# Top-k attention: masks read their exponentials from PSUM, context products move to the selection, turns go by halves

## The chip, the cores and the metric

One core of a Trainium2 chip runs the whole program. The metric is device time in microseconds (us) of one execution; lower is better. Of each version several executions are timed, and one more is recorded by the profiler.

## The reference: what is computed

The program is a chain of seven blocks on 512 tokens. The change is inside one part of one block, an attention of 512 queries over 8192 keys with 4 heads of width 32, in which each query keeps its 32 largest scores:

```python
scores = einsum('bthd,bghd->bhtg', Q, K) / sqrt(DH)      # 4 heads, 512 x 8192, fp32
topv, topi = top_k(scores, 32)
probs = softmax(topv)
attn = zeros_like(scores).at[..., topi].set(probs)
attn_mean = attn.mean(over heads)
c_t = attn_mean @ (x_vision @ Wv)
```

The kernel multiplies `attn_mean` by the 8192 x 384 matrix `x_vision` first (this is the "context product") and by `Wv` in a later function.

## The kernel before

`topk_context` works on one query tile of 128 rows at a time (`tt`, NT = 4 tiles) and in it on one head at a time (`h`, KH = 4). A tile and head is a round; there are 16. A row of 8192 scores is cut into NG = 8 groups of GW = 1024 columns. All matmuls are in fp32.

- TensorE, `scores`: two matmuls of 512 columns (contraction 65 rows) put a group's scores into PSUM banks 0 and 1 or 2 and 3, so two groups can wait there. `turn`: eight 128x128 transposes of the summed attention `acc` into banks 4 and 5. `times_context(k)`: four matmuls of 384 columns, accumulated in bank 6; there are 16 of them (k) per tile, four in each head's round.
- ScalarE, `out_scores`: copies a group's scores to SBUF (`S`). `exponent`: exp of 1024 columns of `S` into one of two SBUF buffers `e`. `out_turned`: copies a turn from PSUM to SBUF (`accT`).
- VectorE, `select`: from the candidates (`cand`) it finds the 32nd largest score of each row; a chain of small instructions, after which ScalarE works out the softmax shift. `mask(h, g)`: one instruction, (S >= threshold) * exp. For head 0 it writes to `acc`, for heads 1 to 3 over `e`. `candidates(r + 1, g)`: four MAX8 instructions of 256 columns on the next round's scores.
- GpSimd adds the masked `e` of heads 1 to 3 to `acc` (L1638).
- SyncE loads keys (`load_keys`, 2048 columns = two groups each) and context (`load_ctx`, 512 rows each), two buffers for either. It waits in order for the scores and then the context product that free a buffer.

Each engine has its order written out by hand, and semaphores join them. While VectorE masks round r, group after group, TensorE and ScalarE make the scores of round r + 1: group g of `S` can be overwritten once it has been masked, VectorE then takes the candidates of the new group. When the last candidates are there, VectorE selects for round r + 1, and the other engines can do little else than what is left in their queues. In this order TensorE makes, for heads 1 to 3, two groups of scores and then one context product, four times; for head 0 of a tile (while VectorE masks head 3 of the tile before) it also turns group g - 2 of the finished `acc` after each group of scores, and a context product follows each pair. The contexts of tile tt's program turn are those of the tile before; the first tile's are of a zeroed `acc`, and the last tile's turns and contexts stand behind the loop.

Of the kernel before, what the change touches and what calls it, by code (L numbers as in the profile page):

```python
# [16 lines left out]
P = 128  # L17
# [1413 lines left out]
def topk_context(nc, io, keys_dram, qz, ident, ca):  # L1431
# [9 lines left out]
    with Phase(nc, "tk") as ph:  # L1441
# [7 lines left out]
        e = [ph.sb(f"e{u}", [P, GW]) for u in range(2)]  # L1449
# [24 lines left out]
        PT = KH * NPC  # L1474
        ctxn = io["ctxN"]

        @block.sync
        def _(sp):
# [10 lines left out]
            with sp.Fori(0, NT) as tt:  # L1489
                for k in range(PT):  # L1490
                    sp.wait_ge(s_done, PT * 2 * tt + 2 * k + 2)
                    load_keys((k + 2) % PT)
                    sp.wait_ge(ca_done, PT * tt + k + 1)
                    load_ctx((k + 2) % PT)
# [7 lines left out]
        def _(pe):  # L1502
            def scores(tt, h, g):
                n = NG * (KH * tt + h) + g
                k = h * NPC + g // 2
                if g % 2 == 0:
                    pe.wait_ge(keys_loaded[k % 2], 16 * (PT // 2 * tt + k // 2 + 1))
                pe.wait_ge(s_out, n + 1)
                for i in range(2):
                    ins = pe.matmul(ps[:, 2 * (g % 2) + i, :], qs[:, h, :],  # L1510
                                    kb[k % 2][:, (g % 2) * GW + i * 512:(g % 2) * GW + (i + 1) * 512],
                                    start=True, stop=True)
                ins.then_inc(s_done, 1)

            def turn(tt, g):

                pe.wait_ge(added, (KH - 1) * NG * tt + g + 1)
                pe.wait_ge(accT_ready, NG * tt + g)
                for i in range(GW // P):
                    ins = pe.transpose(ps[:, 4 + i // 4, (i % 4) * P:(i % 4 + 1) * P],  # L1520
                                       acc[:, (g * 8 + i) * P:(g * 8 + i + 1) * P], ident[:, :])
                ins.then_inc(turned, 1)

            def times_context(tt, k):
                pe.wait_ge(ctx_loaded[k % 2], 16 * (PT // 2 * tt + k // 2 + 1))
                pe.wait_ge(accT_ready, NG * tt + k // 2 + 1)
                if k == 0:
                    pe.wait_ge(ca_out, tt)
                for i in range(4):
                    ins = pe.matmul(ps[:, 6, 0:DV], accT[:, 4 * k + i, :], cn[k % 2][:, i, :],  # L1530
# [1242 lines left out]
```

## Time and profile before

| | us |
|---|---|
| median of 3 executions | 4304.62 (4303.05 to 4311.92) |
| the profiled execution, its own time | 4293.4 |
| its span, first to last instruction | 4291.7 |
| TensorE busy in the span | 3493.5 (81%) |
| VectorE busy | 2848.6 (66%) |
| ScalarE busy | 2087.4 (49%) |
| GpSimd busy | 425.1 (10%) |

The function that is changed runs from about 2296 to 3025 us of the span. TensorE is recorded as two instructions for each of these fp32 matmuls and as one for a transpose, so a group of scores is x4, a whole turn x8, and a context product x8. The granted clock of TensorE stands as a share of full speed, 0.50 or 1.00 (1.2 or 2.4 GHz) or a mean of the two. An engine is idle before an instruction either because something releases it late (the releaser is named) or because of its own queue ("issue").

### The profile page before, as it was taken

The numbers are of one execution on the slowest core, as the hardware profiler recorded it, in microseconds if no ns is written. First come the engines' busy times: TensorE is split into PE (matmuls) and PEld (weight loads), VectorE is DVE, ScalarE is ACT, GpSimd is POOL, SyncE is SP. The second block draws the span as 40 slices with busy tenths as digits, with TensorE's granted clock in tenths as the row PEclk, the third lists the DMA queues.
The fourth block names the chain that finished last, engine by engine and source line by source line (L and its number), as shares of the span: only waits on it lengthen the run. The fifth ranks groups of instructions, "written<-read, shape, count | busy, mean of one in ns | idle before, by whom it ended". The sixth has DMA issues, their size and how long they took to land. (4 is left out here: it accounts for less than half of the span.)

```text
span 4291.7 us, 70714 instructions
## 1 busy us (share of the span) xinstructions
PE 3493.5 (81%) x24768; PEld 2012.7 (47%) x24768; DVE 2848.6 (66%) x3785; ACT 2087.4 (49%) x2459; POOL 425.1 (10%) x162
## 2 busy tenths in 40 slices
PE   0578999999999999997447788785877899898887
PEld 0455656565656565654223344343333465444443
DVE  8928787878787878874452777784331233368897
ACT  5417676767676767763323445452000032156565
POOL 0000000000000000000001423432000000033332
PEclk6579999999999999998678787787989956899998
DMA  3324040313131222210226454453420200377775
GB/s 137 134 84 142 13 130 21 121 32 110 47 95 56 86 69 73 91 51 22 91 79 183 127 155 123 118 154 102 160 91 10 81 0 0 120 274 254 252 256 205
DMA packets 140078, 466.76 MB, mean 109 GB/s; under 512 B 15531, under 2 KB 36523, under 8 KB 134219
## 3 DMA queue, kind: packets, MB, share of 16 engines
q1 hardware_dynamic: 138574, 460.26, 32.0%
q0 software_dynamic: 1344, 4.26, 0.4%
q8 instruction: 114, 1.87, 0.2%
q14 instruction: 46, 0.38, 0.0%
HBM read 424.56 MB, written 19.99 MB: 104 GB/s over the span
## 5 line engine op out<-in xcount | busy, mean ns | idle before, releaser
L706 DVE TENSOR_TENSOR xh_prob_low<-xh_prob 128x1024 bf16<-128x1024 f32 x512 | 626.7, 1226 | 196.5 <-ACT xh_prob L599 196.4
L599 ACT ACTIVATE xh_prob<-xh_ps 128x1024 f32<-128x1024 f32 x512 | 523.3, 1023 | 285.2 <-PE xh_ps L504 259.9
L501 PE MATMUL xh_ps<-xh_v_parts,xh_prob 128*128 (+1 forms) x4096 | 422.0, 220 | 0.3 <-DVE xh_prob_low L706 0.3
L489 PE MATMUL xh_ps<-xh_q_high,xh_k_parts 128*128 128x512 bf16 x1024 | 398.3, 389 | 13.2 <-ACT xh_q_low_max L592 11.5
L504 PE MATMUL xh_ps<-xh_v_parts,xh_prob_low 128*128 (+1 forms) x4096 | 409.0, 192 | 0.0
L491 PE MATMUL xh_ps<-xh_q_low_max,xh_k_high_one 128*128 128x512 bf16 x1024 | 397.8, 388 | 0.0
L501 PEld LDWEIGHTS xh_ps<-xh_v_parts,xh_prob 128*128 128x128 bf16 x4096 | 367.9, 97 | 57.1 <-DVE xh_prob_low L706 0.4
L1510 PE MATMUL tk_ps<-tk_keys,tk_qs 65*128 65x512 f32 x512 | 287.1, 704 | 126.8 <-ACT tk_scores L1561 106.9
L575 ACT CAST xh_prob<-xh_ps 128x1024 bf16<-128x1024 f32 x384 | 375.9, 1015 | 26.7 <-PE xh_ps L480 21.9
L504 PEld LDWEIGHTS xh_ps<-xh_v_parts,xh_prob_low 128*128 128x128 bf16 x4096 | 362.1, 98 | 56.6
L442 PE MATMUL xh_ps<-xh_ctx,x_wk 128*128 128x512 bf16 x1152 | 282.6, 392 | 50.9 <-issue 27.5
L457 PEld LDWEIGHTS xh_ps<-x_wv,xh_ctx 128*128 128x128 bf16 x4608 | 270.6, 101 | 57.6 <-issue 55.9
L457 PE MATMUL xh_ps<-x_wv,xh_ctx 128*128 (+1 forms) x4608 | 292.0, 224 | 0.0
L1638 POOL TENSOR_TENSOR tk_acc<-tk_acc,tk_e 128x1024 f32<-128x1024 f32 x96 | 237.0, 2473 | 411.2 <-DVE tk_e L1704 411.2
L2661 POOL TENSOR_TENSOR moe_wd_parts<-moe_wd,moe_wd_parts 128x2048 bf16<-128x2048 f32 x40 | 163.6, 4107 | 1149.4 <-ACT moe_wd_parts L2500 1149.4
L675 DVE TENSOR_TENSOR xh_prob<-xh_prob 128x1024 bf16<-128x1024 bf16 x360 | 245.8, 689 | 27.3 <-ACT xh_prob L575 16.0
L1530 PE MATMUL tk_ps<-tk_ctx,tk_accT 128*128 128x384 f32 x640 | 239.8, 521 | 10.8 <-DMA tk_ctx<-ctxN 10.7
L1704 DVE SCALAR_TENSOR_TENSOR tk_e<-tk_scores,tk_small,tk_e 128x1024 f32<-128x1024 f32 x96 | 196.5, 2057 | 68.8 <-ACT tk_e L1580 68.2
L1510 PEld LDWEIGHTS tk_ps<-tk_keys,tk_qs 65*128 65x128 f32 x512 | 108.4, 220 | 267.2 <-ACT tk_scores L1561 133.8
L442 PEld LDWEIGHTS xh_ps<-xh_ctx,x_wk 128*128 (+1 forms) x1152 | 105.7, 100 | 220.3 <-DVE xh_k_parts L653 57.0
L1650 DVE MAX8 tk_cand<-tk_scores 128x8 f32<-128x256 f32 x512 | 178.5, 410 | 41.0 <-ACT tk_scores L1561 40.2
L666 DVE TENSOR_REDUCE xh_tmax<-xh_ps 128x2 f32<-128x1024 f32 x128 | 157.0, 1227 | 59.0 <-PE xh_ps L480 58.2
(470 smaller groups left out, 5605.8 us busy)
## 6 DMA issues: line engine op xcount, KB each, us to landing
xh_ctx<-ctx_parts SPq DMA_DIRECT2D x130, 768.0 KB, 4.3
tk_ctx<-ctxN SPq DMA_DIRECT2D x80, 768.0 KB, 4.3
moe_wg<-E_rg SPq DMA_DIRECT2D x22, 2048.0 KB, 7.8
moe_wu<-E_ru SPq DMA_DIRECT2D x22, 2048.0 KB, 7.8
moe_wd<-E_rd SPq DMA_DIRECT2D x22, 2048.0 KB, 8.4
tk_keys<-topk_keys SPq DMA_DIRECT2D x66, 520.0 KB
xh_k_high_one<-xh_k_parts SPq DMA_DIRECT2D x256, 64.0 KB, 2.0
ssm_context<-ctxT SPq DMA_DIRECT2D x16, 768.0 KB, 5.3
```

Of the source, the lines that this page charges most:

```text
L442: ins = pe.matmul(ps[:, 0, :], wk[:, w, c, bass.ds(pr * P, P)], ctxb[u][:, a, c, :], start=(c == 0 and a + w == 0), stop=(c == VC - 1 and ...
L457: ins = pe.matmul(ps[:, v_bank(b), g * P:(g + 1) * P], ctxb[b % 2][:, a, c, g * P:(g + 1) * P], wv[:, w, c, bass.ds(pr * P, P)], start=(c ...
L489: pe.matmul(ps[:, 2 + 2 * (u % 2) + h, :], k1[h][:, bass.ds(gt * P, P)], q1[h][:, :], start=True, stop=False)
L491: ins = pe.matmul(ps[:, 2 + 2 * (u % 2) + h, :], k2[h][:, bass.ds(gt * P, P)], q2[h][:, :], start=False, stop=True)
L501: pe.matmul(ps[:, b, at:at + 2 * XE + 1], phigh[u][:, h, t * P:(t + 1) * P], vv[:, gt, h, 0:2 * XE + 1], start=(first and at == 0), stop=F ...
L504: ins = pe.matmul(ps[:, b, at + XE:at + 2 * XE + 1], plow[u][:, h, t * P:(t + 1) * P], vv[:, gt, h, XE:2 * XE + 1], start=False, stop=last ...
L575: act.copy((rcopy if b else runner)[g - 1], ps[:, bank:bank + 2, :]).then_inc(rough_copied, 1)
L599: act.activation(prob[u][:, :, :], ps[:, 2 + 2 * (u % 2):4 + 2 * (u % 2), :], ACT.Exp, scale=XSCALE).then_inc(p_ready, 1)
L675: dve.tensor_tensor(runner[g - 1], runner[g - 1], rcopy[g - 1], ALU.max).then_inc(copy_used, 1)
L706: dve.tensor_tensor(plow[u][:, :, :], prob[u][:, :, :], phigh[u], ALU.subtract).then_inc(p_low, 1)
L1510: ins = pe.matmul(ps[:, 2 * (g % 2) + i, :], qs[:, h, :], kb[k % 2][:, (g % 2) * GW + i * 512:(g % 2) * GW + (i + 1) * 512], start=True, s ...
L1530: ins = pe.matmul(ps[:, 6, 0:DV], accT[:, 4 * k + i, :], cn[k % 2][:, i, :], start=(k == 0 and i == 0), stop=(k == PT - 1 and i == 3))
```

## The change

- The exponential is made in halves of 512 columns and written to PSUM banks 6 and 7 in place of the SBUF buffers `e`. ScalarE starts `exponent(g + 1)` when both halves of group g have been masked, and makes it ahead of `out_scores(g)`.
- The mask is two instructions of 512 columns that read the exponential from PSUM; for heads 1 to 3 they write to new SBUF buffers `kept`, which GpSimd adds. VectorE itself now waits for GpSimd to free a buffer.
- A turn is made in halves of four transposes through one bank (4), each waiting for ScalarE to have copied the half before; scores are made in halves too, and TensorE's order for head 0 is score half, turn half, score half, turn half. The context accumulates in bank 5.
- A generator `order(h)` gives the order of scores and context products to TensorE and SyncE. For head 0: four pairs of scores, then the four context products. For heads 1 to 3: scores, scores, context, scores, scores, context, context, context.
- Behind the loop, turns and context products of the last tile alternate, and ScalarE copies these turns out during the last round instead of after it.

```diff
+        turn_bank, ca_bank, e_bank = 4, 5, [6, 7]
+        def order(h):
+            late = [0, 0, 0, 0] if h == 0 else [0, 1, 1, 2]
+            at = 0
+            for i in range(NPC):
+                yield h * NPC + i, "scores"
+                while at < late[i]:
+                    yield h * NPC + at, "context"
+                    at += 1
+            for i in range(at, NPC):
+                yield h * NPC + i, "context"
...
-            def turn(tt, g):
+            def turn(tt, g, c):
                 pe.wait_ge(added, (KH - 1) * NG * tt + g + 1)
-                pe.wait_ge(accT_ready, NG * tt + g)
-                for i in range(GW // P):
+                pe.wait_ge(accT_ready, 2 * (NG * tt + g) + c)
+                for i in range(4):
...
                 for h in range(KH):
-                    for g in range(NG):
-                        scores(tt, h, g)
-                        if h == 0:
-                            if g >= 2:
-                                turn(tt, g - 2)
-                            if g % 2 and g > 1:
-                                times_context(tt, g // 2 - 1)
-                        elif g % 2:
-                            times_context(tt, h * NPC + g // 2)
...
+                    for k, piece in order(h):
+                        if piece == "context":
+                            times_context(tt, k)
+                            continue
+                        for g in range(2 * (k - h * NPC), 2 * (k - h * NPC) + 2):
+                            for c in range(2):
+                                scores(tt, h, g, c)
+                                if h == 0 and g >= 2:
+                                    turn(tt, g - 2, c)
+                        if h == 0 and g == NG - 1:
+                            for g in range(NG - 2, NG):
+                                for c in range(2):
+                                    turn(tt, g, c)
             for g in range(NG):
-                turn(NT, g)
-            for k in range(PT):
+                for c in range(2):
+                    turn(NT, g, c)
+                    if g:
+                        times_context(NT, 2 * (g - 1) + c)
+            for k in range(PT - 2, PT):
                 times_context(NT, k)
...
             def out_turned(tt, g):
-                act.wait_ge(turned, NG * tt + g + 1)
-                act.copy(accT[:, 8 * g:8 * g + 8, :], ps[:, 4:6, :]).then_inc(accT_ready, 1)
+                for c in range(2):
+                    act.wait_ge(turned, 2 * (NG * tt + g) + c + 1)
+                    act.copy(accT[:, 8 * g + 4 * c:8 * g + 4 * c + 4, :], ps[:, turn_bank, :]).then_inc(accT_ready, 1)
...
-                act.activation(e[g % 2][:, :], S[:, g * GW:(g + 1) * GW], ACT.Exp,
-                               bias=sm[:, 5:6]).then_inc(e_ready, 1)
+                act.wait_ge(masked, NG + NG * r + g)
+                for c in range(2):
+                    at = g * GW + c * HW
+                    act.activation(ps[:, e_bank[c], :], S[:, at:at + HW], ACT.Exp, bias=sm[:, 5:6]).then_inc(e_ready, 1)
...
                 exponent(tt, h, 0)
-                exponent(tt, h, 1)
                 for g in range(NG):
+                    if g + 1 < NG:
+                        exponent(tt, h, g + 1)
                     if not last:
                         out_scores(r + 1, g)
+                    else:
+                        out_turned(NT, g)
                     if h == KH - 1 and not last and g >= 2:
                         out_turned(tt + 1, g - 2)
-                    if g + 2 < NG:
-                        exponent(tt, h, g + 2)
...
-                dve.scalar_tensor_tensor(acc[:, cols] if h == 0 else e[g % 2][:, :], S[:, cols], sm[:, 6:7],
-                                         e[g % 2][:, :], ALU.is_ge, ALU.mult).then_inc(masked, 1)
+                for c in range(2):
+                    dve.wait_ge(e_ready, 2 * (NG * r + g) + c + 1)
+                    at = g * GW + c * HW
+                    dst = acc[:, at:at + HW] if h == 0 else kept[g % 2][:, c * HW:(c + 1) * HW]
+                    ins = dve.scalar_tensor_tensor(dst, S[:, at:at + HW], sm[:, 6:7], ps[:, e_bank[c], :],
+                                                   ALU.is_ge, ALU.mult)
+                ins.then_inc(masked, 1)
```

SyncE's loop follows `order(h)` in the same way: a load of keys after each pair of scores, a load of context after each context product.

## Rows read from the trace of the kernel before

**Rows 1.** VectorE's order of time: start, length, instruction; first instruction of some selections
```profile
2335.10 0.21 DVE L1656 TENSOR_REDUCE tk_small<-tk_cand 128x1 f32<-128x32 f32 x1 [0.20 <-DVE tk_cand L1650]
...
2488.79 0.21 DVE L1656 TENSOR_REDUCE tk_small<-tk_cand 128x1 f32<-128x32 f32 x1 [3.26 <-issue]
...
2525.49 0.21 DVE L1656 TENSOR_REDUCE tk_small<-tk_cand 128x1 f32<-128x32 f32 x1
...
2564.75 0.21 DVE L1656 TENSOR_REDUCE tk_small<-tk_cand 128x1 f32<-128x32 f32 x1
...
2649.01 0.21 DVE L1656 TENSOR_REDUCE tk_small<-tk_cand 128x1 f32<-128x32 f32 x1 [3.03 <-issue]
...
2802.37 0.21 DVE L1656 TENSOR_REDUCE tk_small<-tk_cand 128x1 f32<-128x32 f32 x1 [0.21 <-DVE tk_cand L1650]
...
2912.92 0.21 DVE L1656 TENSOR_REDUCE tk_small<-tk_cand 128x1 f32<-128x32 f32 x1
```

**Rows 2.** VectorE in order of time: masks of a head 0 and of a head 1
```profile
2503.45 1.27 DVE L1704 SCALAR_TENSOR_TENSOR tk_acc<-tk_scores,tk_small,tk_e 128x1024 f32<-128x1024 f32 x1
...
2545.74 2.27 DVE L1704 SCALAR_TENSOR_TENSOR tk_e<-tk_scores,tk_small,tk_e 128x1024 f32<-128x1024 f32 x1
...
2547.94 1.40 DVE L1650 MAX8 tk_cand<-tk_scores 128x8 f32<-128x256 f32 x4
...
2549.25 2.27 DVE L1704 SCALAR_TENSOR_TENSOR tk_e<-tk_scores,tk_small,tk_e 128x1024 f32<-128x1024 f32 x1
```

**Rows 3.** ScalarE in order of time: one selection's exponentials, and a later one
```profile
2535.25 2.19 ACT L1580 ACTIVATE tk_e<-tk_scores,tk_small 128x1024 f32<-128x1024 f32 x2
...
2546.97 1.15 ACT L1580 ACTIVATE tk_e<-tk_scores,tk_small 128x1024 f32<-128x1024 f32 x1 [1.36 <-POOL tk_acc L1638]
```

**Rows 4.** TensorE in order of time, same round (idle before, releaser in brackets)
```profile
2538.87 3.78 PE L1510 MATMUL tk_ps<-tk_keys,tk_qs 65*128 65x512 f32 x4 [7.41 <-ACT tk_scores L1561]
...
2546.82 4.68 PE L1530 MATMUL tk_ps<-tk_ctx,tk_accT 128*128 128x384 f32 x8
...
2551.33 3.60 PE L1510 MATMUL tk_ps<-tk_keys,tk_qs 65*128 65x512 f32 x8
...
2554.77 2.75 PE L1530 MATMUL tk_ps<-tk_ctx,tk_accT 128*128 128x384 f32 x8
```

**Rows 5.** TensorE in order of time: scores alone, twice
```profile
2302.46 10.60 PE L1510 MATMUL tk_ps<-tk_keys,tk_qs 65*128 65x512 f32 x12 [15.52 <-DMA tk_keys<-topk_keys]
...
2445.77 4.71 PE L1510 MATMUL tk_ps<-tk_keys,tk_qs 65*128 65x512 f32 x8 [1.36 <-ACT tk_qs L1568]
```

**Rows 6.** TensorE in order of time, the end: last turns, then the context products
```profile
2946.74 1.94 PE L1520 MATMUL tk_ps<-ident,tk_acc 128*128 128x128 f32 x8 [16.52 <-ACT tk_accT L1565]
...
2967.27 6.95 PE L1530 MATMUL tk_ps<-tk_ctx,tk_accT 128*128 128x384 f32 x16
...
2975.85 5.65 PE L1530 MATMUL tk_ps<-tk_ctx,tk_accT 128*128 128x384 f32 x16 [1.63 <-DMA tk_ctx<-ctxN]
...
3022.02 2.85 PE L1530 MATMUL tk_ps<-tk_ctx,tk_accT 128*128 128x384 f32 x8 [0.81 <-DMA tk_ctx<-ctxN]
```

**Rows 7.** busy time by stretch, granted clock (PEclk): last turns; a head-1 round
```profile
core 0: us, PE busy (x) PEld busy (x) DVE busy (x) ACT busy (x) POOL busy (x), PEclk, DMA share, GB/s
2946.70:2967.20 20.50, 13.30 (x56) 11.10 (x57) 2.41 (x1) 6.07 (x6) 3.68 (x2) 0.50 0.00 1
2551.30:2569.50 18.20, 18.20 (x49) 8.91 (x47) 17.00 (x37) 6.46 (x7) 9.42 (x4) 1.00 0.67 207
```

**Rows 8.** VectorE, then GpSimd, in order of time, in two other blocks of the program
```profile
2077.42 2.73 DVE L198 SCALAR_TENSOR_TENSOR X<-kl_ps,kl_sc,X 128x512 f32<-128x512 f32 x4 [16.66 <-PE kl_ps L240]
...
3783.11 2.29 DVE L2608 TENSOR_TENSOR X<-moe_ps,X 128x2048 f32<-128x2048 f32 x1 [5.32 <-PE moe_ps L2446]
...
3777.65 8.12 POOL L2661 TENSOR_TENSOR moe_wd_parts<-moe_wd,moe_wd_parts 128x2048 bf16<-128x2048 f32 x2 [826.11 <-ACT moe_wd_parts L2500]
```

**Rows 9.** groups by line and shape, ScalarE: busy, mean ns
```profile
L2168 ACT COPY ca_probT<-ca_ps 128x512 f32<-128x512 f32 x16 | 9.4, 585 | 22.5 <-PE ca_ps L2103 22.5
```

**Rows 10.** DMA issues: size, us from issue to landing
```profile
tk_ctx<-ctxN SPq DMA_DIRECT2D x80, 768.0 KB, 4.3
```

More of the change, by code:

```diff
@@ L1448, in topk_context @@
         accT = ph.sb("accT", [P, NGT, P])
-        e = [ph.sb(f"e{u}", [P, GW]) for u in range(2)]
+        kept = [ph.sb(f"kept{u}", [P, GW]) for u in range(2)]
         cand = ph.sb("cand", [P, G // CH, 8])
@@ L1489, in _ @@
             with sp.Fori(0, NT) as tt:
-                for k in range(PT):
[L1491 to L1494, printed above, removed]
+                for h in range(KH):
+                    for k, piece in order(h):
+                        if piece == "scores":
+                            sp.wait_ge(s_done, PT * 2 * tt + 2 * k + 2)
+                            load_keys((k + 2) % PT)
+                        else:
+                            sp.wait_ge(ca_done, PT * tt + k + 1)
+                            load_ctx((k + 2) % PT)
             for k in range(PT - 2):
@@ L1502, in _, with scores @@
         def _(pe):
[L1503 removed]
+            def scores(tt, h, g, c):
                 n = NG * (KH * tt + h) + g
                 k = h * NPC + g // 2
[L1506 removed]
+                if g % 2 == 0 and c == 0:
                     pe.wait_ge(keys_loaded[k % 2], 16 * (PT // 2 * tt + k // 2 + 1))
[L1508 to L1513, printed above, removed]
[L1515 removed]
+                if c == 0:
+                    pe.wait_ge(s_out, n + 1)
+                at = (g % 2) * GW + c * HW
+                ins = pe.matmul(ps[:, 2 * (g % 2) + c, :], qs[:, h, :], kb[k % 2][:, at:at + HW], start=True, stop=True)
+                if c:
+                    ins.then_inc(s_done, 1)
+            def turn(tt, g, c):
                 pe.wait_ge(added, (KH - 1) * NG * tt + g + 1)
[L1518 to L1521 removed]
+                pe.wait_ge(accT_ready, 2 * (NG * tt + g) + c)
+                for i in range(4):
+                    at = g * GW + c * HW + i * P
+                    ins = pe.transpose(ps[:, turn_bank, i * P:(i + 1) * P], acc[:, at:at + P], ident[:, :])
                 ins.then_inc(turned, 1)
@@ L1625, in _ @@
                 stage(NT - 1, h, h == KH - 1)
-            for g in range(NG):
-                out_turned(NT, g)
             act.wait_ge(ca_done, PT * NT + PT)
-            act.copy(ca[:, NT, :], ps[:, 6, 0:DV]).then_inc(ca_out, 1)
+            act.copy(ca[:, NT, :], ps[:, ca_bank, 0:DV]).then_inc(ca_out, 1)
         @block.gpsimd
@@ L1638, in _ @@
                         pool.tensor_tensor(acc[:, g * GW:(g + 1) * GW], acc[:, g * GW:(g + 1) * GW],
-                                           e[g % 2][:, :], ALU.add).then_inc(added, 1)
+                                           kept[g % 2][:, :], ALU.add).then_inc(added, 1)
         @block.vector
```

28 lines of the change are left out of this document (11 added, 17 removed).

## The prediction

> **What bounds the kernel now.** The changed function runs from 2296 to 3025 us, so only there can time move. I read VectorE's order of time first, since the selections are a clock of the whole loop: one starts each round [rows 1]. A tile of four rounds takes 153.7 (2335.10 to 2488.79), the next 160.2, the third 153.4 (2649.01 to 2802.37), the three rounds behind it 110.6. A head-1 round is 39.3 (2525.49 to 2564.75); head 2 is alike. The selection is 9.8 of it, from 2525.49 to the first exponential at 2535.25 [rows 1, 3].
>
> Inside the round a mask of heads 1 to 3 takes 2.27 where one of head 0, with GpSimd idle, takes 1.27. With the four MAX8 (1.31 from start to start) a group costs 3.51 (2545.74 to 2549.25) [rows 2]; ScalarE's exponential waits for GpSimd too [rows 3]. TensorE is nearly as close: two groups of scores and a context product take 6.0 at the full clock (2551.33 to 2554.77 is 3.44, the product 2.6), 3.0 a group [rows 4]. So a faster mask alone would meet TensorE next. And each round begins with TensorE at half clock after an idle stretch: one group 3.78 there, 3.44 for two later; the product that follows, 4.68 instead of 2.75 [rows 4]. At the end VectorE and GpSimd are done, and 16 context products run alone from 2967.27 to 3024.9, paced by their loads [rows 6].
>
> **The clock, which decides most below.** Scores alone did not bring it up: 12 in a row took 10.60, 3.5 a group, half clock all through. A pair that began after a gap of 1.36 took 4.71, not 3.60: it fell within scores [rows 5]. Turns with ScalarE's copy between them (7 turns of 1.94 in 20.5 us) ran at 0.50 throughout; scores and context products without gaps stayed at 1.00 [rows 7].
>
> **Masks.** Removed: 128 masks of 1024 columns; added: 256 of 512 from PSUM. The nearest row is the same operation from PSUM in another block, four in 2.73, 0.68 each, so 1.36 a group. Does it still wait for GpSimd? An add of a PSUM and an SBUF input ran 2.29 at 3783.11 while GpSimd worked until 3785.77 [rows 8], 1.12 ns a column: no wait. So a group costs VectorE 1.36 + 1.31 = 2.7 instead of 3.51 (head 0: 2.5 to 2.7, a loss of 0.2). GpSimd's adds then stay behind VectorE.
>
> **Exponentials.** Twice as many, half as long: 0.72 each by estimate (1.15 for 1024, less 512 columns at the 0.83 ns between a 1024 and a 512 copy) [rows 3, 7, 9]. Bounds are 0.585 (a copy) and 1.15. Two take 1.3, a copy out 1.0 (6.07 for six [rows 7]): 2.3 on ScalarE, hidden under VectorE's 2.7; uncovered it would cost 0.2 a group. The new wait is for the group before to be masked; the copy-out of scores and TensorE's next group queue behind it. First mask: 2.3 from the first exponential's start (0.72, two halves 1.4, hand-overs).
>
> **Head-1 and head-2 rounds.** TensorE restarts 2.4 after the first mask (exponential 1.3, copy 1.0, hand-over 0.1), at half clock as now, since scores and idle time precede it. Two groups at 3.5 are 7.0, the context product 4.6 (4.68 in [rows 4]; 2.6 to 5.2 possible), the fifth group 1.9, its copy 1.0: 16.9. From there VectorE has four times MAX8 and two masks, 5.2 + 2.7, and the hand-over: 25 after the first mask. Round: 9.8 + 2.3 + 25 = 37, against 39.3. Were TensorE never late it would be 2.3 + 8 groups at 2.7 = 33.5. The other three products (2.6 each, one waiting for its load) and the first pair of scores fit into the next selection, and SyncE's keys, now queued in the new order, are loaded a pair ahead. Eight such rounds: -18.
>
> **Turn stretches** (head 3 of three tiles, and the first pass before any mask). This is what gets worse. In program order TensorE has half turn, score half, half turn, score half; ScalarE copies the group of scores out and only then the half turn for which the next half turn waits. So each group is one chain: half turn 0.9, score half 1.75, half turn 0.9, score half 1.75, drain 0.3, copy 1.0, half copy 0.55 = 7.1 at half clock, or 0.45 + 0.86 + 0.45 + 0.86 + 0.15 + 1.0 + 0.55 = 4.3 at full. Behind TensorE's waiting half turn stand the next group's scores, and VectorE's candidates wait for those. I take 7.1: with no context products and ScalarE's gap in each cycle, the nearest row is the stretch of turns at 0.50 [rows 7]. The round: selection 9.8, first mask 2.3, to group 2's copy 8.1 (2.4, then 4.7 of TensorE, 1.0), five cycles 35.5, MAX8 1.4 = 57.1. The first pass: scores from 2302.46, group 2 out at 2315.2 (three groups and a half turn at half clock, 11.7, and the copy), 35.5, 1.4: selection at 2352 instead of 2335.1, +17.
>
> **Head-0 rounds.** All four context products now follow the turns. From the last copy of scores: five half turns and copies, 1.7 each, 8.3; product 4.6, second 2.6, the third 4.3 after the end of the first because its load is issued there [rows 10], the fourth likewise after the second: done 9.6 behind the first, at 22.5. Only then come the first scores, 1.9 and copy 1.0: 25.4. VectorE, long done with the selection, has eight times MAX8 and six masks left, 18.6: 44.0. Its own selection began 1.5 after that last copy, so from selection to selection it is 42.5, or 39.4 where the loop's turn-round (3.1, the "issue" wait in [rows 1]) is absorbed.
>
> **The end.** Turns of the last tile now begin with its first addition. Selection 2912.92 + 9.8 + 2.3 = 2925.0; addition 2.5, half turn, copy, half turn, copy, half turn: first product 6.8 later, at 2931.8 instead of 2967.27. The 16 products go at their loads' pace (two in 2.85 + 4.3 = 7.1) and the half turns fit beside the waits: -35.5 [rows 1, 6, 10]. Bounds: -25 if each turn adds to the pace, -40.
>
> **Sum.** Tile 1: 42.5 + 2 x 37 + 57.1 + 3.1 = 176.7, +23.0. Tile 2: 39.4 + 74 + 57.1 + 3.1 = 173.6, +13.4. Tile 3, without a turn-round: 170.5, +17.1. The last three rounds: 116.5, +5.9. With the first pass +17 and the end -35.5: +41. A short return of the clock in some turn stretch is likely; I take 5 off: +36. On the profiled execution's 4293.4 that is 4329; it is 11 below the median, so the forecast is 4304.6 + 36 = 4341.
>
> **Rivals.**
> - *Full clock in the turn stretches* (faster). The cycle is 4.3, 2.8 less in 20 cycles, 56, and the half turns ahead of the products save some 12 more: 41 - 68 = -27, 4278. For: TensorE is busy in 5.3 of such a cycle's 7.1 us. Against: [rows 5, 7]. The kernel is faster from a cycle of about 5.4 down. The Trainium skill, page "TensorE: Matmul & The Clock Gate", section "What's actually happening", says that the default is throttled and that activity releases it; by that rule the scores of a turn stretch would bring the full clock, and the time would be this rival's. Twelve score matmuls' records in 10.60 us speak against it here [rows 5]. Chance 0.20.
> - *Turn stretches mixed*: half of the cycles at 4.3: -28, 4313. Chance 0.12.
> - *Head-1 and head-2 rounds run at VectorE's pace*, as the products in the selection keep the clock up: 33.5 for 37, -28: 4313. Against: scores and a pause come between. Chance 0.08.
> - *Masks still wait for GpSimd*, so the change doesn't do what it says: rounds stay at 39.3, +18: 4359. Against: [rows 8]. Chance 0.05.
> - *More cold time in the head-1 and head-2 rounds* (product wholly at half clock, then scores falling back): +2 to 3 a round, 4361. Chance 0.10.
> - The forecast itself: 0.45, between 4322 and 4358.
>
> A change within 0.2% (8.6 us) is about what a measurement of this kernel cannot tell from none. Faster: the first rival and a little of the second, 0.23. Same: the middle of second and third, 0.11. Slower: 0.66. The range takes in part of the faster rival: 4282 to 4362.
>
> **What would show it.** Masks from PSUM near 0.7 each beside busy GpSimd; selections 37 apart after heads 0 and 1, near 57 after head 3; half turns at their longer length, with PEclk near 0.5 around them; scores waiting behind four products after head 0; the first product of the end near 35 us earlier. I am wrong if PEclk is 1.0 in the turn stretches, or if their cycle is shorter because ScalarE's copies overlap more than I have them.

## The result, and the profile after

The changed kernel takes 4323.1 us, median of 7 runs (4311.65 to 4339.85), against 4307.4 for the kernel before: ratio 1.0045, 95% interval 1.0027 to 1.0063. It is slower, by 16 us where 36 were forecast.

The two profiled executions say where. From the first score to the last context product the function took 722.4 us before (2302.46 to 3024.87) and takes 754.2 after (2312.77 to 3066.95): +31.8. The rest of the program is the same code and differs from run to run: span less function is 3569.3 us before, 3565.1 after, and 3568 to 3597 in the profiled executions of the experiments below. So a single time says little about ten microseconds of the function, and the function is what I compare from here on. In a second execution of code that is the same up to the last selection (the run "the end alone" below) that part of the function took 609.96 us where the kernel before has 610.46 (2302.46 to 2912.92). Why the medians differ by 16 and the profiled functions by 32 can't be split further, since only one execution of each has a trace; the kernel before was profiled in an execution of 4293.4 us, 14 under its median, the changed one in one of 4321.0.

Where the 31.8 come from is a table of busy time by stretch of the changed kernel. The stretches are the first pass, then the rounds that begin with the selections of heads 0 to 3 of the first tile, then the last selection to the end:

```profile
core 0: us, PE busy (x) PEld busy (x) DVE busy (x) ACT busy (x) POOL busy (x), PEclk, DMA share, GB/s
2312.77:2361.89 49.12, 39.48 (x80) 18.50 (x80) 11.33 (x33) 14.01 (x20) 1.18 (x1) 0.50 0.26 70
2361.89:2405.14 43.25, 38.09 (x95) 19.28 (x96) 27.13 (x74) 21.75 (x33) 0.00 (x0) 0.83 0.48 141
2405.14:2440.22 35.08, 32.00 (x72) 15.11 (x71) 27.21 (x74) 18.81 (x28) 18.82 (x8) 0.85 0.52 156
2440.22:2476.95 36.73, 30.29 (x65) 14.19 (x64) 27.31 (x73) 18.79 (x28) 18.80 (x8) 0.81 0.50 145
2476.95:2536.35 59.40, 44.16 (x100) 20.99 (x98) 28.06 (x74) 26.82 (x43) 18.73 (x8) 0.58 0.26 75
2988.99:3066.95 77.96, 58.42 (x204) 34.31 (x202) 17.10 (x41) 20.56 (x37) 18.73 (x8) 0.91 0.48 171
```

The same stretches before, all from selection to selection: first pass 32.6, head 0 32.2, head 1 39.3 (as in [rows 1]), head 2 39.3, head 3 42.8, the end 111.95 (2912.92 in [rows 1] to 3024.87). Over the whole function that makes: first pass +16.5, four head-0 rounds +30.2, eight head-1 and head-2 rounds -28.3, three head-3 rounds +47.4, the end -34.0; sum +31.8.

**What got better.** A pair of half masks, VectorE in order of time, head 1 (start, length, instruction; in brackets idle time before and who ended it):

```profile
2420.84 1.39 DVE L1725 SCALAR_TENSOR_TENSOR tk_kept<-tk_scores,tk_small,tk_ps 128x512 f32<-128x512 f32 x2
2422.15 1.40 DVE L1665 MAX8 tk_cand<-tk_scores 128x8 f32<-128x256 f32 x4
2423.46 1.39 DVE L1725 SCALAR_TENSOR_TENSOR tk_kept<-tk_scores,tk_small,tk_ps 128x512 f32<-128x512 f32 x2
```

From mask to mask 2.62 us, where [rows 2] have 3.51. And the end, TensorE:

```profile
3008.02 4.53 PE L1547 MATMUL tk_ps<-tk_ctx,tk_accT 128*128 128x384 f32 x8
3012.39 0.60 PE L1538 MATMUL tk_ps<-ident,tk_acc 128*128 128x128 f32 x4
...
3016.61 2.85 PE L1547 MATMUL tk_ps<-tk_ctx,tk_accT 128*128 128x384 f32 x8 [0.61 <-DMA tk_ctx<-ctxN]
...
3064.10 2.85 PE L1547 MATMUL tk_ps<-tk_ctx,tk_accT 128*128 128x384 f32 x8 [1.12 <-DMA tk_ctx<-ctxN]
```

The first product comes 19.03 us after the last selection (54.35 in [rows 1, 6]), and the sixteen take 58.9 at their loads' pace, with the half turns made beside the waits.

**What got worse.** The turn stretch, TensorE, one cycle from the first row to the last:

```profile
2325.81 1.11 PE L1538 MATMUL tk_ps<-ident,tk_acc 128*128 128x128 f32 x4 [1.59 <-ACT tk_accT L1585]
2326.72 1.91 PE L1528 MATMUL tk_ps<-tk_keys,tk_qs 65*128 65x512 f32 x2
2328.43 1.06 PE L1538 MATMUL tk_ps<-ident,tk_acc 128*128 128x128 f32 x4
2329.28 1.91 PE L1528 MATMUL tk_ps<-tk_keys,tk_qs 65*128 65x512 f32 x2
2332.78 1.12 PE L1538 MATMUL tk_ps<-ident,tk_acc 128*128 128x128 f32 x4 [1.59 <-ACT tk_accT L1585]
```

6.97 us a group. The bracket is ScalarE's, which copies the scores first and only then the half turn:

```profile
2331.23 1.01 ACT L1580 COPY tk_scores<-tk_ps 128x1024 f32<-128x1024 f32 x1 [3.68 <-PE tk_ps L1528]
2332.14 0.59 ACT L1585 COPY tk_accT<-tk_ps 128x512 f32<-128x512 f32 x1
2333.94 0.58 ACT L1585 COPY tk_accT<-tk_ps 128x512 f32<-128x512 f32 x1 [1.21 <-PE tk_ps L1538]
```

Two stretches of such cycles, the first pass and the first tile's head 3, show half clock throughout (column PEclk):

```profile
2325.81:2353.69 27.88, 21.53 (x48) 10.57 (x48) 5.69 (x18) 8.34 (x12) 0.00 (x0) 0.50 0.16 39
2497.08:2531.93 34.85, 26.91 (x60) 13.21 (x60) 12.63 (x30) 15.24 (x23) 10.98 (x5) 0.50 0.14 34
```

And behind them, in head 0, the scores stand behind four products, 14.8 us after the first of these starts:

```profile
2368.75 7.60 PE L1547 MATMUL tk_ps<-tk_ctx,tk_accT 128*128 128x384 f32 x16
2377.92 5.81 PE L1547 MATMUL tk_ps<-tk_ctx,tk_accT 128*128 128x384 f32 x16 [1.57 <-DMA tk_ctx<-ctxN]
2383.56 7.11 PE L1528 MATMUL tk_ps<-tk_keys,tk_qs 65*128 65x512 f32 x16
```

### The profile page after: what moved, and what is told of

It reads as the page before. It is cut to its first block and busy times, and to the rows that moved or that the text cites. A ratio compares the mean times of both kernels' runs of the same rounds, so it can differ in the third digit from the quotient of the medians.

```text
span 4319.2 us, 71327 instructions
## 1 busy us (share of the span) xinstructions
PE 3554.5 (82%) x24768; PEld 2028.1 (47%) x24768; DVE 2790.9 (65%) x3913; ACT 2112.4 (49%) x2627; POOL 413.6 (10%) x162
## 3 DMA queue, kind: packets, MB, share of 16 engines
q1 hardware_dynamic: 138574, 460.26, 31.8%
## 5 line engine op out<-in xcount | busy, mean ns | idle before, releaser
L501 PEld LDWEIGHTS xh_ps<-xh_v_parts,xh_prob 128*128 128x128 bf16 x4096 | 367.8, 97 | 57.1 <-DVE xh_prob_low L706 0.4
L1528 PE MATMUL tk_ps<-tk_keys,tk_qs 65*128 65x512 f32 x512 | 316.0, 761 | 45.5 <-ACT tk_scores L1580 26.1
L1547 PE MATMUL tk_ps<-tk_ctx,tk_accT 128*128 128x384 f32 x640 | 256.5, 555 | 38.1 <-DMA tk_ctx<-ctxN 37.9
L1653 POOL TENSOR_TENSOR tk_acc<-tk_acc,tk_kept 128x1024 f32<-128x1024 f32 x96 | 225.4, 2353 | 507.3 <-DVE tk_kept L1725 507.3
L1547 PEld LDWEIGHTS tk_ps<-tk_ctx,tk_accT 128*128 128x128 f32 x640 | 137.8, 220 | 156.7 <-issue 92.8
L1580 ACT COPY tk_scores<-tk_ps 128x1024 f32<-128x1024 f32 x128 | 128.9, 1007 | 139.6 <-PE tk_ps L1528 135.3
```

The source lines that it names most:

```text
L501: pe.matmul(ps[:, b, at:at + 2 * XE + 1], phigh[u][:, h, t * P:(t + 1) * P], vv[:, gt, h, 0:2 * XE + 1], start=(first and at == 0), stop=F ...
L1528: ins = pe.matmul(ps[:, 2 * (g % 2) + c, :], qs[:, h, :], kb[k % 2][:, at:at + HW], start=True, stop=True)
L1547: ins = pe.matmul(ps[:, ca_bank, 0:DV], accT[:, 4 * k + i, :], cn[k % 2][:, i, :], start=(k == 0 and i == 0), stop=(k == PT - 1 and i == 3))
```

## The experiments

My theory after the result: the loss is the serial chain of a turn stretch, at half clock, and the four products behind it; masks and end pay as forecast. Rivals: GpSimd paces the turn stretches; loads do; the masks gain nothing where TensorE and ScalarE set the rounds. The rounds that expectations call those behind heads 0 and 1 are the head-1 and head-2 rounds. Times are medians of 5 to 12 runs, each with its ratio to the kernel before on the same chip (the changed kernel: 4323.1, 1.0045); "function" is first score to last product of the one profiled execution of each (722.4 before, 754.2 after).

| run | median us | ratio to before, 95% | function us |
|---|---|---|---|
| masks read SBUF | 4376.1 | 1.0153 (1.0121 to 1.0185) | 800.0 |
| end alone, on the kernel before | 4270.4 | 0.9915 (0.9898 to 0.9933) | 689.1 |
| heads 1 to 3 in the old order | 4357.5 | 1.0105 (1.0083 to 1.0128) | 774.7 |
| products back in head 0 | 4303.9 | 0.9987 (0.9971 to 1.0003) | 721.0 |
| half turn copied first | 4295.7 | 0.9969 (0.9947 to 0.9991) | 694.2 |
| gaps filled with products | 4276.0 | 0.9924 (0.9905 to 0.9944) | 693.9 |
| gaps filled with turns | 4300.4 | 0.9981 (0.9958 to 1.0004) | 712.3 |
| copied first and filled | 4265.3 | 0.9891 (0.9872 to 0.9910) | 683.5 |
| copied first, products back | 4259.4 | 0.9883 (0.9860 to 0.9906) | 684.4 |
| full rows | 4273.6 | 0.9910 (0.9887 to 0.9933) | 680.6 |
| full rows, on the kernel before | 4297.2 | 0.9975 (0.9950 to 1.0000) | 709.4 |
| copied first, products back, full rows | 4229.2 | 0.9815 (0.9799 to 0.9830) | 644.4 |

### Masks that read SBUF

```diff
-act.activation(ps[:, e_bank[c], :], S[:, at:at + HW], ACT.Exp, bias=sm[:, 5:6])
+act.activation(es[:, c, :], S[:, at:at + HW], ACT.Exp, bias=sm[:, 5:6])
-... scalar_tensor_tensor(dst, S[...], sm[:, 6:7], ps[:, e_bank[c], :], ALU.is_ge, ALU.mult)
+... scalar_tensor_tensor(dst, S[...], sm[:, 6:7], es[:, c, :], ALU.is_ge, ALU.mult)
```

> Changed kernel, but the exponentials go to SBUF instead of PSUM, in the same halves and the same order, and the masks read them there. Theory A (the source in PSUM is what frees the masks from GpSimd): a half mask of heads 1 to 3 takes 1.1 us or more while GpSimd adds, against 0.74 in the changed kernel; a group costs VectorE 3.6 us instead of 2.8, the rounds after heads 0 and 1 go from 35.0 and 36.6 to 38 to 40, and the kernel is 25 to 45 us longer than the changed one. Theory B (rounds are bound by TensorE and ScalarE anyway, and faster masks bought nothing): the masks get longer but the rounds stay within 1 us, and the kernel within 10 us.

The masks by group (busy, mean ns of one), heads 1 to 3 and head 0 of this run:

```profile
L1726 DVE SCALAR_TENSOR_TENSOR tk_kept<-tk_scores,tk_small,tk_es 128x512 f32<-128x512 f32 x192 | 208.4, 1125 | 91.3 <-ACT tk_es L1598 91.3
...
L1726 DVE SCALAR_TENSOR_TENSOR tk_acc<-tk_scores,tk_small,tk_es 128x512 f32<-128x512 f32 x64 | 44.9, 744 | 15.3 <-ACT tk_es L1598 15.3
```

and of the changed kernel:

```profile
L1725 DVE SCALAR_TENSOR_TENSOR tk_kept<-tk_scores,tk_small,tk_ps 128x512 f32<-128x512 f32 x192 | 134.0, 740 | 93.3 <-ACT tk_ps L1597 93.3
L1725 DVE SCALAR_TENSOR_TENSOR tk_acc<-tk_scores,tk_small,tk_ps 128x512 f32<-128x512 f32 x64 | 44.6, 737 | 15.1 <-ACT tk_ps L1597 15.1
```

Of the masks only those that run beside GpSimd's sums differ, 1125 ns for 740; the head-1 and head-2 rounds go from 35.0 and 36.6 to 40.2 and 39.8, all eight by 34.2 us, and the function loses 45.8 (53 by median, where 25 to 45 were expected). Theory A holds: without the source in PSUM the eight rounds would not have gained their 28.3. The Trainium skill, page "VectorE: DVE Perf Modes", section "Two Vector instructions with no wait between them", says that where a Vector instruction has two SBUF inputs, the second is read through an interface shared with GpSimd. The four times agree with it: only masks with both tensors in SBUF are slower, and only beside GpSimd (1125 ns; 744 without it, 740 and 737 with one input in PSUM).

### The end alone

On the kernel before; ScalarE copies the last tile's turns out within the last round:

```diff
             for g in range(NG):
                 turn(NT, g)
-            for k in range(PT):
+                if g:
+                    times_context(NT, 2 * g - 2)
+                    times_context(NT, 2 * g - 1)
+            for k in range(PT - 2, PT):
                 times_context(NT, k)
...
+                    else:
+                        out_turned(NT, g)
```

> Kernel before, with the change of its end alone: the last tile's turns (whole ones) are copied out within the last round of masks, and two context products follow each turn. Theory A (the last tile's turns and products had stood idle behind the masks, and nothing else of the end counts): the first product comes some 20 us after the last selection instead of 54.35, the 16 products keep the 57.6 to 59 us of their loads, and the kernel is 33 to 36 us shorter than the one before. Theory B (ScalarE's copies of the turns hold the exponentials of the last round up, and the products among the turns run slower): half of it or less is left, 5 to 15 us.

The first product starts at 2937.21, 20.2 us after the last selection; the products take 58.9, the function is 33.3 shorter. TensorE there:

```profile
2935.48 1.94 PE L1520 MATMUL tk_ps<-ident,tk_acc 128*128 128x128 f32 x8 [1.19 <-ACT tk_accT L1568]
2937.21 6.97 PE L1530 MATMUL tk_ps<-tk_ctx,tk_accT 128*128 128x384 f32 x16
```

Theory A; by median it is 38.6 us shorter. This part needs nothing of the others: without it the changed kernel's function would be some 33 us worse still, if the parts add up, as the changed kernel's -34.0 suggests.

### Heads 1 to 3 in the old order

```diff
-late = [0, 0, 0, 0] if h == 0 else [0, 1, 1, 2]
+late = [0, 0, 0, 0] if h == 0 else [1, 2, 3, 4]
```

> Changed kernel, but the products of heads 1 to 3 stand where they stood before, one behind each pair of scores, instead of none, one, one and two; head 0 keeps its order. Theory A (in the rounds after heads 0 to 2 TensorE sets the pace once the masks are fast, so products moved into the selection are worth their time): two more products of 2.6 us stand ahead of the last pair of scores, the rounds after heads 0 to 2 lose 2 to 5 us each, 25 to 55 us in all against the changed kernel. Theory B (VectorE sets the pace of these rounds and the order is worth nothing): the same within 8 us.

20.5 us lost in the function, 34 by median. The head-1 and head-2 rounds lose 0.4 to 3.4 us each, the head-0 rounds 1.7 to 2.6, the head-3 rounds nothing. Theory A, with smaller losses than the 2 to 5 us a round that it expected: the products moved into the selection do pay in the rounds of heads 0 to 2.

### Products back in head 0

```diff
-late = [0, 0, 0, 0] if h == 0 else [0, 1, 1, 2]
+late = [0, 1, 2, 3] if h == 0 else [0, 1, 1, 2]
```

> Changed kernel, but in the turn stretches one context product of head 0 again follows the second, third and fourth pair of scores, as in the kernel before; the other heads keep the new order. Theory A1 (the products between the scores are what kept TensorE's clock up there: it was 0.81 over the first pass of the kernel before, and is 0.50 in the changed one): the clock comes up in the turn stretches, which lose 5 to 10 us each although they hold three products more, and the head-0 rounds lose 6 to 8 us each since only one product stands ahead of the next scores: 45 to 70 us shorter than the changed kernel, 4253 to 4278. Theory A2 (the pause for ScalarE's copies keeps the clock down whatever stands between): each product adds 4.1 to 4.6 us less the 0.6 of a copy beside it, so 10 to 12 us to a turn stretch, and the head-0 round gives 9 to 13 back: the same within 12 us.

Between the two theories: 33.2 us less in the function, 19 by median. The head-0 rounds come to 33.0 to 35.7, 6.8 to 7.8 us less, which is nearly all of it; the turn rounds give 1.1 to 1.3 although they hold three products more, since TensorE comes up to full clock during the first product and stays there until near the end of the stretch (PEclk 0.72 over a turn round, 0.58 in the changed kernel). The pause of 1.59 stays in each cycle at full clock too.

### The half turn copied first

```diff
+                    turning = h == KH - 1 and not last and g >= 2
+                    if turning:
+                        out_half(tt + 1, g - 2, 0)
                     if not last:
                         out_scores(r + 1, g)
...
+                    if turning:
+                        out_half(tt + 1, g - 2, 1)
```

> Changed kernel, but in the turn stretches ScalarE copies the first half turn out before it copies the group of scores out; nothing else is moved. Theory A (the loss sits in one serial chain per group: TensorE's second half turn waits for a copy that stands behind the copy of scores, and the clock stays at half because of that wait): the wait of 1.59 us per group goes, the cycle falls from 6.97 us to 5.2 to 5.4 even if the clock stays at half, and to about 3.5 (ScalarE: 1.0 + 2 x 0.59 + 2 x 0.68) if it rises with the waits gone. 20 such cycles: between 32 and 70 us shorter than the changed kernel, so 4255 to 4290. Theory B (the turn stretches are paced by GpSimd's sums of 2.35 us and the masks, and the copies only wait along with them): the same within 8 us. Theory C (the loss sits in the four products behind the turns in head 0, whose loads are waited for): the same within 8 us.

The function is 60.0 us shorter, the median, 4295.7, is 27 below the changed kernel's and 6 above what theory A allowed; in the profiled execution the rest of the program took 27 us more than in that of the changed kernel. GpSimd and the loads (theories B and C) are out, as neither was touched. But the row that taught most is the clock. Two stretches of the same instructions in this run, from the first pass and from the second tile's turn stretch:

```profile
2326.40:2336.23 9.83, 9.05 (x42) 4.64 (x41) 4.80 (x15) 6.25 (x9) 0.00 (x0) 1.00 0.38 99
2615.61:2644.90 29.29, 29.21 (x71) 15.76 (x69) 15.82 (x36) 17.94 (x28) 14.64 (x7) 0.50 0.15 38
```

In the second TensorE is busy for 29.21 of 29.29 us, and stays at half clock to the end. The chain is gone there, its place taken by TensorE itself at 5.1 us a group, two halves of each kind (start, length):

```profile
2621.07 1.06 PE L1538 MATMUL tk_ps<-ident,tk_acc 128*128 128x128 f32 x4
2621.92 1.91 PE L1528 MATMUL tk_ps<-tk_keys,tk_qs 65*128 65x512 f32 x2
2623.63 1.06 PE L1538 MATMUL tk_ps<-ident,tk_acc 128*128 128x128 f32 x4
2624.48 1.91 PE L1528 MATMUL tk_ps<-tk_keys,tk_qs 65*128 65x512 f32 x2
```

So half clock does not need the pause. Whether the pause helped to hold the clock down is less clear: without it two of the four stretches came up (the first pass and the first turn round, 17.3 and 15.4 us shorter), where in the changed kernel none did. The other two stayed at half clock, and their rounds are 9.2 and 8.9 us shorter, which is the price of the copy order by itself, 1.8 us in each of five groups. So the 60 us are not the wait alone. The Trainium skill, "TensorE: Matmul & The Clock Gate", section "What's actually happening", sets the clock by how busy TensorE has been; a stretch with 0.08 us of idle time in 29 that stays at 0.50 does not fit that, and the measurement decides.

### The gaps filled

```diff
+            def fill(tt):
+                pe.wait_ge(ca_out, tt)
+                for i in range(6):
+                    pe.matmul(ps[:, ca_bank, 0:P], ident[:, :], ident[:, :], start=True, stop=True)
...
                                 if h == 0 and g >= 2:
+                                    if c:
+                                        fill(tt)
                                     turn(tt, g - 2, c)
```

> Changed kernel, but TensorE multiplies the identity by itself six times, 128 columns each, into the columns that the context products use later, ahead of the second half turn of each group in the turn stretches; no result of these is read. They fall into the wait of 1.59 us. Theory A (what a turn stretch costs beyond its work is the clock: TensorE sits at half speed because it pauses in each cycle): with the pause filled the granted clock in the turn stretches is 1.0, the cycle falls from 6.97 to 4.3 to 4.8 us, and the kernel is 40 to 55 us shorter than the changed one, about 4270 to 4283. Theory B (the clock follows something else, such as the turns or the 65-row scores themselves): the fillers take about 2.6 us at half clock against a wait of 1.6, the cycle becomes 8.0, and the kernel is some 20 us longer, 4343.

The clock comes up and the cycle is 4.44 us. A stretch of the first pass, where the changed kernel has 0.50:

```profile
2326.29:2344.05 17.76, 16.75 (x97) 11.50 (x97) 5.71 (x18) 8.35 (x12) 0.00 (x0) 1.00 0.25 60
```

60.3 us less in the function: theory A in its numbers; that the pause was the reason does not follow, by the run above. The next run keeps the place and changes what fills it.

```diff
-                    pe.matmul(ps[:, ca_bank, 0:P], ident[:, :], ident[:, :], start=True, stop=True)
+                    pe.transpose(ps[:, ca_bank, 0:P], ident[:, :], ident[:, :])
```

> Changed kernel with the fillers of the earlier run, but each is a turn of the identity (a transpose of 128 columns) instead of a product of it by itself: six ahead of the second half turn of each group in the turn stretches, results read by nothing. Theory A (turns bring the clock up as products of 128 rows do): as with the products, turn stretches at 0.8 to 0.96, their cycle 4.44 us, 4276 within 8 us. Theory B (turns do not count for the clock, which is why a pauseless stretch of turns and 65-row scores stayed at half): the turn stretches stay at 0.50 to 0.59, the cycle is about 6.97 to 7.2 since six of them at half clock take about 1.4 to 1.7 us, and the kernel is the same as the changed one within 10 us, 4313 to 4333.

Neither theory. The first pass stays at half clock from its first turn on, though the pause in its groups is down to 0.31 us; the three turn rounds come up to full (46.9, 46.9 and 43.5 us):

```profile
2319.62:2358.83 39.21, 37.35 (x103) 22.28 (x101) 8.59 (x26) 11.93 (x17) 0.00 (x0) 0.50 0.17 41
2494.42:2516.63 22.21, 17.54 (x90) 10.49 (x91) 12.66 (x30) 15.24 (x23) 11.05 (x5) 1.00 0.23 53
```

Its twelve times spread from 4273 to 4325. What decides between the two levels with turns as fillers stays open.

### Both faults mended

The copy order together with four fillers of the first kind for each group, and together with the products back in head 0 (the edits as above).

> Changed kernel with the first half turn copied out ahead of the scores, and with four products of the identity by itself (128 columns each, whose results nothing reads) ahead of each second half turn. Theory A (copy order and clock are two separate costs): the copy order takes the wait out of the chain, the fillers keep the clock at 0.9 or more in the turn stretches, and the turn rounds come to 40 to 43 us, at ScalarE's 3.4 to 3.6 a group; 15 to 30 us shorter than the copy order alone, 4265 to 4280. Theory B (one of the two is enough, as both remove the same wait): as the fillers alone, 4276 within 6 us, or slower, since the fillers now stand in a TensorE that no longer waits: turn rounds of 46 to 52.

> Changed kernel with two of the earlier edits together: ScalarE copies the first half turn out ahead of the scores, and one context product of head 0 follows the second, third and fourth pair of scores. Theory A (the two faults add up: the copy order costs the pause, the products behind the turns cost the head-0 rounds, and a TensorE without pauses keeps its clock): head-0 rounds of 33 to 35 us, turn rounds of 42 to 46 with the clock at 0.8 or more, 65 to 85 us shorter than the changed kernel in the function, about 4240 to 4265 as a whole. Theory B (the products bring the turn stretches back to the pace of TensorE at half clock): head-0 rounds of 33 to 35, but turn rounds of 52 to 58, and no gain over the copy order alone, 4290 to 4300.

Theory A both times, 4265 and 4259: turn rounds of 41.0 to 44.1 with the fillers and of 45.1 to 48.0 with the products, at their longest 1 and 2 us above what was expected; with the products the head-0 rounds are 33.0 to 35.0 as well. A turn round of the second run:

```profile
2451.40:2499.43 48.03, 39.67 (x121) 19.81 (x120) 27.65 (x73) 27.86 (x45) 18.81 (x8) 0.81 0.42 126
```

### Full rows

The scores' contraction of 65 rows is the one that is less than 128 in TensorE's work in this function. This run fills it up to 128 with zeros.

```diff
-kb = [ph.sb(f"keys{u}", [AUG, PC]) for u in range(2)]
+kb = [ph.sb(f"keys{u}", [P, PC]) for u in range(2)]
-qs = ph.sb("qs", [AUG, KH, P])
+qs = ph.sb("qs", [P, KH, P])
...
-sp.dma_start(kb[k % 2][:, :], keys_dram...
+sp.dma_start(kb[k % 2][0:AUG, :], keys_dram...
-act.copy(qs[:, :, :], qz...
+act.copy(qs[0:AUG, :, :], qz...
...
+for t in (kb[0][64:P, :], kb[1][64:P, :], qs[64:P, :, :]):
+    dve.memset(t, 0.0).then_inc(blank, 1)
```

> Changed kernel, but the 65 rows of the queries and of the keys that the scores multiply are followed by 63 rows of zeros, set once; columns, order and results are the same. Asked because the copy order alone left stretches in which TensorE worked without a pause for 28 us, on scores of 65 rows and turns, at half clock all through. Theory A (scores of 65 rows do not bring the clock up, scores of 128 rows do): the granted clock of the turn stretches rises from 0.50 to 0.59 to 0.9 or more though the pause of 1.59 us stays; their cycle falls from 6.97 to 4.3 to 4.6 us, the rounds behind heads 0 and 1 come to 33.3 to 34.5, and the kernel is 55 to 85 us shorter than the changed one, 4238 to 4268. Theory B (rows of zeros do nothing, or the pauses hold the clock down all the same): the cycle stays 6.97 and the kernel the same within 8 us.

73.6 us less in the function, from rows of zeros, and 49.5 by median; the profiled execution is at the low end of six times between 4249 and 4282. The memsets stand ahead of the function: TensorE waits 19.93 us for its first score instead of 15.25. The changed kernel's first scores, then this run's from the first score on, and its turn stretch as one row:

```profile
2312.77 8.89 PE L1528 MATMUL tk_ps<-tk_keys,tk_qs 65*128 65x512 f32 x10 [15.25 <-DMA tk_keys<-topk_keys]
```
```profile
2316.23 6.61 PE L1530 MATMUL tk_ps<-tk_keys,tk_qs 128*128 128x512 f32 x10 [19.93 <-DMA tk_keys<-topk_keys]
...
2325.72 0.66 PE L1540 MATMUL tk_ps<-ident,tk_acc 128*128 128x128 f32 x4 [1.59 <-ACT tk_accT L1587]
...
2330.16 0.66 PE L1540 MATMUL tk_ps<-ident,tk_acc 128*128 128x128 f32 x4 [1.59 <-ACT tk_accT L1587]
```
```profile
2325.72:2347.92 22.20, 14.24 (x60) 6.90 (x61) 7.03 (x22) 10.43 (x15) 0.00 (x0) 1.00 0.24 54
```

The pause of 1.59 us is still there, TensorE is busy for 14.24 of 22.20 us, and the clock is 1.00; in the stretch without pauses above it was 0.50. The first five score halves (x10) took 6.61 with 128 rows, the last of them at full clock, and 8.89 with 65, all at half. The cycle is 4.44, the head-1 and head-2 rounds are 33.7 where TensorE had kept them at 35.0 and 36.6 (33.5 was the forecast for a TensorE that is never late). Theory A; the median, 4273.6, is 6 us above its range.

> Kernel before, with the 65 rows of the scores filled up to 128 with zeros, as in the run of the changed kernel with full rows (4273.6). Theory A (the clock was the price of the change, not of the kernel before, whose rounds wait for masks and GpSimd): rounds behind heads 0 and 1 stay at 39.0 to 39.3, turn rounds give 3 to 5 us each and the first pass 2 to 3; 5 to 20 us shorter than before, 4287 to 4302; with full rows on both sides the change would then be some 15 to 30 us faster, where it was 16 slower with 65 rows. Theory B (half clock cost the kernel before as much as the changed one): 40 us or more shorter, 4267 or less, and the change is worth nothing at full clock either.

The kernel before gets only 13.0 us out of full rows in the function, 6.3 by median: its head-1 rounds stay at 39.3 to 39.4 at a clock of 0.83 to 0.91, since masks and GpSimd set them. Theory A, though its terms came out otherwise: the turn rounds give 0.3 to 2.7 us, not 3 to 5, and the first pass 4.6, not 2 to 3. So the sign of the change hangs on the clock: with 65 rows it costs 31.8 us of the function, with 128 it gives 28.8 (709.4 to 680.6), and by ratios 0.9910 against 0.9975. But the end alone accounts for these 28.8: it gives 34.7, and the head-1 and head-2 rounds 46.2, while the head-0 rounds cost 31.4, the turn rounds 15.7 and the first pass 4.9. Without its end the change costs 5.8 us of the function even at full clock, until copy order and head 0's products are mended too, as in the next run.

> Changed kernel with three edits together: the first half turn copied out ahead of the scores, one context product of head 0 behind the second, third and fourth pair of scores, and the 65 rows of the scores filled up to 128 with zeros. Theory A (the rows of the scores decide the clock): the clock is near 1.0 through the scores' rounds; heads 0 to 2 come to 33 to 34 us a round, turn rounds to 41 to 44, and the kernel is 20 to 35 us shorter than the first two edits alone, 4225 to 4240. Theory B (the clock is not held by the rows): as the first two alone, 4259 within 8 us.

4229.2, 77 us below the kernel before as timed beside it (4306.6), and the fastest of all. A head-1 round and a turn round:

```profile
2373.67:2407.32 33.65, 27.19 (x66) 12.89 (x65) 27.24 (x74) 18.82 (x28) 18.87 (x8) 0.90 0.55 159
2441.01:2487.08 46.07, 33.85 (x120) 17.29 (x118) 27.65 (x74) 27.60 (x45) 18.83 (x8) 0.93 0.44 131
```

Rounds of heads 0 to 2 take 32.9 to 34.0; turn rounds of 42.9 to 46.1 end above the 41 to 44 expected.

## Why the prediction was right, and where it was not

- **Turn stretches**: forecast 7.1 us a group in one chain at half clock, measured 6.97; round 57.1, measured 56.2 and, with the turn-round of the loop, 59.4 (forecast 60.2); first pass +17, measured +16.5. The chain is shown by the copy order: where the clock stayed at half, a round without the wait was 9 us shorter. The reason given for the half clock, no context products and ScalarE's gap in each cycle, was half wrong. The gap does not decide it, as the run with full rows has it at 1.00 and a stretch without it stood at 0.50. The products do bring the clock up (head 0's products back: full clock from the first of them on), but it can come up without them. In the first pass of the kernel before it rose 2.1 us behind the twelve records of scores in [rows 5] on which "Scores alone did not bring it up" rests. Between them lay one whole turn, and the first product came later, at 2317.47:

```profile
2302.46:2315.18 12.72, 12.72 (x21) 6.08 (x22) 3.74 (x11) 3.41 (x4) 0.91 (x1) 0.50 0.54 149
2315.18:2317.47 2.29, 2.29 (x13) 1.40 (x11) 0.48 (x2) 1.31 (x2) 0.00 (x0) 1.00 0.00 0
```

  So these rows did not settle the level that the forecast took; that it was the right one is partly luck. What decides between the two levels with 65 rows stays open; that the 65 rows matter is shown by the full rows.
- **Head-0 rounds**: forecast 42.5 and 39.4, measured 43.25, 39.9, 40.0 and 42.9. From the first product to the scores it is 14.8 us for 14.2.
- **Masks**: 2.7 a group forecast, 2.62 measured, with no wait for GpSimd; shown by the run that puts the exponentials back into SBUF.
- **The end**: -35.5 forecast, -34.0 measured, -33.3 in the run of it alone.
- **The step that was mis-sized**: "Two groups at 3.5 are 7.0, the context product 4.6" and with it "25 after the first mask. Round: 37". TensorE did restart 2.3 us after the first mask, but at full clock; it fell to half within the pair and was up again before the product ended (PEclk 0.65 over the pair, 0.65 over the product, 1.00 behind it):

```profile
2419.43 5.95 PE L1528 MATMUL tk_ps<-tk_keys,tk_qs 65*128 65x512 f32 x8 [1.18 <-ACT tk_scores L1580]
2425.16 4.12 PE L1547 MATMUL tk_ps<-tk_ctx,tk_accT 128*128 128x384 f32 x8
2429.12 7.11 PE L1528 MATMUL tk_ps<-tk_keys,tk_qs 65*128 65x512 f32 x16
```
```profile
2419.43:2425.16 5.73, 5.73 (x8) 2.19 (x9) 5.64 (x14) 4.63 (x7) 5.02 (x4) 0.65 0.28 80
2425.16:2429.12 3.96, 3.96 (x9) 2.22 (x8) 3.96 (x11) 3.27 (x5) 3.71 (x2) 0.65 0.52 130
2429.12:2436.07 6.95, 6.95 (x17) 2.96 (x16) 4.84 (x12) 4.28 (x6) 4.22 (x3) 1.00 0.61 184
```

  The pair took 5.7 instead of 7.0 and the product 4.0 instead of 4.6, so the fifth group starts 9.7 us after the restart instead of 11.6, and the rounds measure 35.0 (head 1) and 36.6 (head 2). Eight of them give -28.3, not -18. The nearest row, the 4.68 and 3.78 of [rows 4], had been a restart after 7.41 us of idle time; here it was 1.18, after a pair at full clock (3.60).
- **"I take 5 off"** for a return of the clock in some turn stretch. None came: the first two stretches read 0.50, and the two later head-3 rounds have the same 0.58 as the first. Without it the sum was +41; the function measured +31.8, of which the eight rounds explain 10.
- **The rivals**: "Full clock in the turn stretches" did not come about in this kernel; with full rows it did, with a cycle of 4.44 us for its 4.3 and 4273.6 us for its 4278. The nearness of the last two is in part chance, as full rows shorten the head-1 and head-2 rounds too. "Turn stretches mixed" did not come about either (0.50 and 0.58). "Head-1 and head-2 rounds run at VectorE's pace" (33.5) was half right, with 35.0 and 36.6; "More cold time" in them went the other way. "Masks still wait for GpSimd" fell with the masks' 740 ns.
- **The total**: +36 was forecast for the function, which measured +31.8; the medians moved by +16. The function was close partly by luck: 10 us too dear in the eight rounds, against 5 taken off for a clock that did not return. Why the medians moved by 16 us less than that, no run shows; the median lies 1 us inside the forecast's 4322 to 4358.

## What to carry to other kernels

Price a TensorE stretch at the clock that the nearest row with the same kind of work had, and look at the clock behind that row too: with the products gone and a pause in their place the turn stretches stayed at half clock, and the same change costs 32 us of the function here and gives 29 where the clock stays up. Then ask what each part gives by itself: the end alone on the kernel before gave 33 us of the function, more than the whole change gives even with full rows. Where matmuls use fewer rows than the array has, try them filled up with zeros before anything is reordered; it cost three memsets here and gave 74 us of the function (49.5 by median). Where two engines hand one buffer to and fro, put the copy that the other engine waits for first: swapping two copies was worth 9 us in a round that stayed at half clock, 60 in the function of the profiled execution and 27 by median.

## What the hardware showed that I had not expected

- TensorE can be busy for 29.21 of 29.29 us and stay at half clock, on 65-row scores and turns; the same instructions ran at full clock over 9.83 us of the same execution. With 128 rows, 63 of them zeros, it ran at 1.00 while busy for 14.24 of 22.20 us.
- At one clock the rows cost no time: a score half of 512 columns (x2) takes 1.02 us at full clock with 65 rows and with 128.
- A mask with one input in PSUM takes 740 ns beside GpSimd's 2.35 us sums, as it does without them (737); with both inputs in SBUF 1125 and 744.
